# A one-core attention and gated-feed-forward kernel: two subtractions move between VectorE's two maxima, a row's transfer moves from SyncE to ScalarE, and the last stage adds its parts at other times

### What does this kernel compute?

```python
xn = layernorm(x)                                  # x: (8, 256, 512) float32
c_q, c_kv = xn @ Wq_down, xn @ Wkv_down            # latent 64
q_c, k_c, v_c = (c @ W).reshape(b, s, 128, 4)      # 128 heads of 4 content columns
q_r = (xn @ Wq_rope).reshape(b, s, 128, 64)        # 64 more columns of q for each head
k_r = xn @ Wk_rope                                 # shared by all heads
scores = (q_c . k_c + q_r . k_r) / sqrt(68)
s = (softmax(scores) @ v_c).reshape(b, s, 512) @ Wo
g = silu(qlora(silu(qlora(xn, w1q)) * qlora(xn, w3q), w2q))   # hidden 1376, rank 2, weights tiled 4 times
out = x + s * g
```

### Which lines change?

- The content rows of a turn are held as four blocks. Before, ScalarE wrote block 0, VectorE block 2, and GpSimd copied block 0 into 1 and 3. Now ScalarE writes blocks 1 and 2 in one instruction and VectorE blocks 0 and 3 in one; GpSimd's two copies and its waits for them are gone. ScalarE's is issued in step 1 of a turn in place of step 0, VectorE's in step 3 between the two maxima in place of the end of step 0.
- VectorE's remainder (the low part of one tile of probabilities) is issued one body later: at the beginning of step 0, and in step 2 between the two maxima, in place of the end of every odd step.
- The transfer of `mrow` is issued by ScalarE between its two exponentials, in place of SyncE.
- Two turns of the first group run ahead of the projection and not within it.
- In the last stage GpSimd adds two parts per output tile, alternating with the residual, and normalises after the chunk. The high and low parts of the attention output are made at tiles 8 to 10 of the same chunk's feed-forward, no longer tile by tile in the chunk before (chunk 0: at tiles 3 and 4). The first chunk's parts load earlier, into free tiles.

```diff
@@ scalar
-                nc.scalar.activation(content[parity % 2][:, 0, :], c_in[64:128, :], ACT.Copy).then_inc(ct_hi, 1)
+                nc.scalar.activation(content[parity % 2][:, 1:3, :], twice(c_in), ACT.Copy).then_inc(ct_hi, 1)
...
+                rows = k % 2 and at.live(k - 3) and (not ending or k == STEPS + 1)
+                if rows and not ending:
                     max_row(at, k - 3, ob[0:16, 1, 0:128])
                 if at.live(k - 4) and k - 4 < STEPS:
                     exponentials(at, k - 4, 0)
+                if rows:
+                    if ending:
                         max_row(at, k - 3, sx[0:16, 0, 0:128])
+                    p = (k - 3) // 2
+                    act.wait_ge(mrow_ready, at.g * (STEPS // 2) + p + 1)
+                    act.dma_start(slot1[KC:KC + 1, 2 * (p % 2):2 * (p % 2) + 2, :, :, :].bitcast(F32),
+                                  mrow[:, p % 2, :].bitcast(F32)).then_inc(mrow_in[p % 2], 16)
+                if at.live(k - 4) and k - 4 < STEPS:
                     exponentials(at, k - 4, 1)
...
-                if s == (2 if at.first and k < NS else 0) and k < STEPS and at.live(k + NS):
+                if s == (2 if at.first and k < NS else 1) and k < STEPS and at.live(k + NS):
                     content_hi(k // NS + 1, at.turn(k) + 1)
@@ vector
-                nc.vector.tensor_tensor(c[:, 2, :], c_in[64:128, :], c[:, 0, :], ALU.subtract).then_inc(ct_lo, 1)
+                nc.vector.tensor_tensor(c[:, 0:4:3, :], twice(c_in), c[:, 1:3, :], ALU.subtract).then_inc(ct_lo, 1)
...
+                split = k % 2 == 0 and at.live(k - 5) and at.split(k - 5)
+                if split and k % NS == 0:
+                    remainder(at, k - 5)
...
-                    for half in range(2):
-                        maxima(at, k - 1, half)
-                if k % NS == (2 if at.first and k < NS else 0) and k < STEPS and at.live(k + NS):
-                    content_lo(k // NS + 1, at.turn(k) + 1)
-                if k % 2 and at.live(k - 4) and at.split(k - 4):
-                    dve.wait_ge(hi_done[1][1], at.pairs(k - 4))
-                    nc.vector.tensor_tensor(pw[:, k % NS, 1, 1], pf[:, 3], pw[:, k % NS, 1, 0],
-                                            ALU.subtract).then_inc(lo_done[1][1], 1)
+                    maxima(at, k - 1, 0)
+                    if split and k % NS == 2:
+                        remainder(at, k - 5)
+                    if k % NS == 3 and k < STEPS and at.live(k + 1):
+                        content_lo(k // NS + 1, at.turn(k) + 1)
+                    maxima(at, k - 1, 1)
@@ sync
-                if k % 2 and at.live(k - 3) and not (at.last and k > STEPS):
-                    max_rows(at, k - 3)
@@ last stage, ScalarE and VectorE
-                if starting(c) and m == 3:
-                    for kt in range(KD):
-                        output_hi(0, kt)
+                if m in (8, 9):
+                    for kt in (0, 1) if m == 8 else (2, 3):
+                        output_hi(c, kt)
...
-                if starting(c) and m in (3, 4):
-                    for kt in (0, 1) if m == 3 else (2, 3):
-                        output_lo(0, kt)
+                if m in (9, 10):
+                    for kt in (0, 1) if m == 9 else (2, 3):
+                        output_lo(c, kt)
```

More of the change, by code:

```diff
@@ L94, in wait, with blocks_of, twice @@
         eng.wait_ge(semaphore, value)
+def blocks_of(c):
+    return c[64:128, :].rearrange("p (i n) -> p i n", i=4)
+def twice(c_in):
+    return c_in[64:128, :].unsqueeze(1).broadcast_to([64, 2, CH])
 def load_w(sp, w_stage, wq_rope, g, s, w_staged):
@@ L143, in attn_ffn_layer @@
         ct_lo = sem("ct_lo")
-        ct_copy = sem("ct_copy")
         w_staged = [sem(f"w_staged{s}") for s in range(2)]
@@ L175, in attn_ffn_layer @@
                            xh, xl, kc, krlh, c_in, ident, w_stage, wh, wl, wq_rope, w_staged, w_hi, w_ready, probs, stage,
-                           stored, c_loaded, ct_hi, ct_lo, ct_copy, lora_raw, pre, mk, own, xn_even, xs_sum)
+                           stored, c_loaded, ct_hi, ct_lo, lora_raw, pre, mk, own, xn_even, xs_sum)
             parts = attention(nc, sb, sem, at_sems, passed, xh, xl, kc, krlh, c_in, probs, w_stage, wh, wl, wq_rope,
                               w_staged, w_hi, w_ready, ident, unit, pf, pw, v_dram, c_dram, o_dram, stored, c_loaded, ct_hi, ct_lo,
-                              ct_copy, pre, *first[5:])
+                              pre, *first[5:])
         ends = finish(nc, sb, at_sems, passed, sem, x_tok, xh, xl, parts[5], lora_raw, mk, ident, stored, s_dram, o_dram, r_dram, wo, w1qT, b1T, w3qT,
@@ L221, in project_inputs @@
                    xh, xl, kc, krlh, c_in, ident, w_stage, wh, wl, wq_rope, w_staged, w_hi, w_ready, probs, stage,
-                   stored, c_loaded, ct_hi, ct_lo, ct_copy, lora_raw, pre, mk, own, xn_even, xs_sum):
+                   stored, c_loaded, ct_hi, ct_lo, lora_raw, pre, mk, own, xn_even, xs_sum):
     NTL = CH // 128
@@ L394, in gpsimd @@
             pool.wait_ge(w_ready, NS)
[L395 to L399, removed]
             blocks_summed(NC - 1)
@@ L451, in scalar @@
                     act.wait_ge(c_loaded, 32)
-                    nc.scalar.activation(kc[64:128, 0:CH], c_in[64:128, :], ACT.Copy).then_inc(ct_hi, 1)
+                    nc.scalar.activation(blocks_of(kc)[:, 1:3, :], twice(c_in), ACT.Copy).then_inc(ct_hi, 1)
         def vector(dve):
@@ L548, in vector @@
                     dve.wait_ge(ct_hi, 1)
-                    nc.vector.tensor_tensor(kc[64:128, 2 * CH:3 * CH], c_in[64:128, :], kc[64:128, 0:CH],
+                    nc.vector.tensor_tensor(blocks_of(kc)[:, 0:4:3, :], twice(c_in), blocks_of(kc)[:, 1:3, :],
                                             ALU.subtract).then_inc(ct_lo, 1)
@@ L624, in attention @@
 def attention(nc, sb, sem, at_sems, passed, xh, xl, kc, krlh, c_in, probs, w_stage, wh, wl, wq_rope, w_staged, w_hi,
-              w_ready, ident, unit, pf, pw, v_dram, c_dram, o_dram, stored, c_loaded, ct_hi, ct_lo, ct_copy, pre, store_tile, empty_tile, raise_up):
+              w_ready, ident, unit, pf, pw, v_dram, c_dram, o_dram, stored, c_loaded, ct_hi, ct_lo, pre, store_tile, empty_tile, raise_up):
     KC = 64 + 3 * HD * PH
@@ L646, in attention @@
         vt = sb(ctx, "vt", [128, 3, 4 * PH * NS * HD], BF16)
-        content = [c[64:128, :].rearrange("p (i n) -> p i n", i=4) for c in (kc, kx)]
+        content = [blocks_of(c) for c in (kc, kx)]
         krh = kc[0:64, :]
@@ L746, in content_split @@
             hold(sp, passed, ct_lo, at.turn(k) + 1)
-            hold(sp, passed, ct_copy, 2 * at.turn(k) + 2)
         def first_content(sp):
@@ L755, in sync @@
         def sync(sp, head, tail):
[L756 to L760, removed]
             def copy_queries(at, k):
@@ L838, in body @@
                         pool.wait_ge(k1_filled, k + 3)
[L839 to L850, removed]
                 if at.live(k - 4) and k - 4 < STEPS:
@@ L907, in planes @@
                             ins.then_inc(vx_ready, 2)
[L909 to L914, removed]
             def refill(g, s):
@@ L948, in body @@
                     act.wait_ge(ct_lo, 1)
-                    act.wait_ge(ct_copy, 2)
                     act.wait_ge(slot_zeroed, 1)
@@ L969, in body @@
                 ending = at.last and k > STEPS
-                if k % 2 and at.live(k - 3) and not ending:
+                rows = k % 2 and at.live(k - 3) and (not ending or k == STEPS + 1)
+                if rows and not ending:
                     max_row(at, k - 3, ob[0:16, 1, 0:128])
@@ L973, in body @@
                     exponentials(at, k - 4, 0)
-                    if ending and k == STEPS + 1:
+                if rows:
+                    if ending:
                         max_row(at, k - 3, sx[0:16, 0, 0:128])
[L976 to L979, removed]
+                    p = (k - 3) // 2
[3 more added lines that the diff above has]
+                if at.live(k - 4) and k - 4 < STEPS:
                     exponentials(at, k - 4, 1)
@@ L1034, in content_lo, with remainder @@
                 dve.wait_ge(ct_hi, t + 1)
-                nc.vector.tensor_tensor(c[:, 2, :], c_in[64:128, :], c[:, 0, :], ALU.subtract).then_inc(ct_lo, 1)
+                nc.vector.tensor_tensor(c[:, 0:4:3, :], twice(c_in), c[:, 1:3, :], ALU.subtract).then_inc(ct_lo, 1)
+            def remainder(at, k):
+                dve.wait_ge(hi_done[1][1], at.pairs(k))
+                nc.vector.tensor_tensor(pw[:, k % NS, 1, 1], pf[:, 3], pw[:, k % NS, 1, 0],
+                                        ALU.subtract).then_inc(lo_done[1][1], 1)
             def maxima(at, k, half):
@@ L1157, in project @@
                 for c in range(KD):
-                    if c == 2 and k % NS == 0 and at.live(k - 2 * NS):
+                    if c == 2 and k % NS == 0 and at.live(k - 2 * NS) and at.split(k - 2 * NS):
                         turn(at, k - 2 * NS)
```

(61 more changed lines are left out.)

### What does the profiler show before the change?

One profiled execution on the slowest core, in us unless ns is written; L12 is line 12 of the kernel. 1 busy time (PEld: TensorE's weight loads), 2 busy tenths in 40 slices (PEclk: granted clock), 3 DMA queues, 4 the chain that ended last, 5 costly groups with the idle time before them and its releaser, 6 DMA issues.

```text
span 2046.7 us, 41685 instructions
## 1 busy us (share of the span) xinstructions
PE 1883.9 (92%) x12538; PEld 1479.3 (72%) x12538; DVE 1457.1 (71%) x1510; ACT 1386.3 (68%) x1884; POOL 1411.2 (69%) x1470
## 2 busy tenths in 40 slices
PE   9899999999999989998999999999999999887898
PEld 7777777777777767777777777777777777664666
DVE  8567777777776767677777777777767676565555
ACT  5557777777777777777777777777777776543222
POOL 5318787878778787878787878787877878104452
PEclk9999999999999999999999999999999999998999
DMA  8744444444444444444444444444444444555442
GB/s 262 205 92 109 92 107 91 104 96 99 102 100 91 94 104 91 108 93 110 90 106 91 105 96 99 102 100 104 93 99 90 108 92 99 138 125 162 146 134 72
DMA packets 186536, 225.23 MB, mean 110 GB/s; under 512 B 59710, under 2 KB 113758, under 8 KB 186462
## 3 DMA queue, kind: packets, MB, share of 16 engines
q1 hardware_dynamic: 186438, 224.57, 46.8%
q10 hardware_dynamic: 48, 0.03, 0.0%
HBM read 61.26 MB, written 35.65 MB: 47 GB/s over the span
## 4 chain that ended last, share of the span: by engine, by line
PE 38%; DVE 15%; DMA 15%; issue 13%; SPq 12%; POOL 2%; ACT 1%; DVEq 0%; ACTq 0%; POOLq 0%
PE st L1129 11%; DMA slot<-mrow 10%; PE pj L1163 8%; PE sx L1142 7%; DVE slot L1049 6%; PE ob L1095 6%; DVE mx L1041 6%; PE ob L1163 3%; SPq L740 2%; SPq L790 2%; DMA x_raw_h<-o_scratch 2%; SPq L736 2%; DVE kx L1035 1%; DVE pw L1063 1%; SPq L99 1%
## 5 line engine op out<-in xcount | busy, mean ns | idle before, releaser
L866 POOL TENSOR_TENSOR pw<-pf,pw 128x1024 f16<-128x1024 f32 x348 | 791.9, 2290 | 253.9 <-ACT pw L1022 214.0
L1041 DVE TENSOR_REDUCE mx<-sx 128x4 fp32r<-128x1024 f32 x512 | 627.1, 1225 | 450.0 <-PE sx L1142 445.2
L1129 PE MATMUL st<-slot,k 128*128 128x512 f32 x1024 | 418.2, 408 | 55.5 <-DMA slot<-mrow 47.0
L1013 ACT ACTIVATE pf<-st 128x1024 f32<-128x1024 f32 x464 | 446.5, 1011 | 33.0 <-PE st L1129 30.7
L1142 PEld LDWEIGHTS sx<-k,slot 88*128 88x128 f32 x2048 | 307.4, 191 | 165.6 <-DVE mx L1041 112.6
L1022 ACT ACTIVATE pw<-pf 128x1024 f16<-128x1024 f32 x348 | 355.2, 1055 | 93.0 <-PE ob L1095 82.3
L1142 PE MATMUL sx<-k,slot 88*128 88x256 f32 x2048 | 344.6, 291 | 75.5 <-DVE mx L1041 58.8
L1129 PE MATMUL st<-slot,krlh 128*128 128x512 f32 x1024 | 405.9, 396 | 0.0
L957 ACT ACTIVATE slot<-ob 64x512 fp32r<-64x512 f32 x256 | 151.6, 592 | 218.6 <-PE ob L1163 215.5
L1129 PEld LDWEIGHTS st<-slot,k 128*128 128x128 f32 x1024 | 194.3, 190 | 122.9 <-issue 82.6
L1129 PEld LDWEIGHTS st<-slot,krlh 128*128 128x128 f32 x1024 | 195.1, 191 | 36.3
(11 more groups left out here) (246 smaller groups left out, 2575.9 us busy)
## 6 DMA issues: line engine op xcount, KB each, us to landing
slot<-slot SPq DMA_DIRECT2D x256, 256.0 KB, 3.1
k<-kc SPq DMA_DIRECT2D x256, 128.0 KB
w_stage<-in_Wq_rope SPq DMA_DIRECT2D x64, 256.0 KB, 4.5
o_scratch<-o_sb SPq DMA_DIRECT2D x256, 64.0 KB
c_scratch<-stage SPq DMA_DIRECT2D x32, 256.0 KB, 3.1
c_in<-c_scratch SPq DMA_DIRECT2D x128, 64.0 KB, 2.2
k<-kc SPq DMA_DIRECT2D x128, 48.0 KB
k<-kx SPq DMA_DIRECT2D x128, 48.0 KB
```

The lines of the kernel that those rows point to most:

```text
L866: nc.gpsimd.tensor_tensor(pw[:, s, kt, 1], pf[:, 2 * odd + kt], pw[:, s, kt, 0], ALU.subtract).then_inc(lo_done[kt][odd], 1)
L1013: nc.scalar.activation(dst, st[:, kt], ACT.Exp, scale=SCALE).then_inc(exp_done, 1)
L1041: nc.vector.tensor_reduce(mx[:, p, lo:lo + 4], sx[:, :, :].rearrange("p a (b k) -> p (a b) k", b=2), axis=AX.X, op=ALU.max).then_inc(red_d ...
L1129: last = nc.tensor.matmul(st[:, kt, h, :].rearrange("p (e n) -> p e n", e=PH), kk, q[:, s, :, h, :], start=(n == 0), stop=(n == 1))
```

### How long did it take before?

| what | value |
|---|---|
| median of 3 runs (lowest to highest) | 2048.97 us (2047.34 to 2050.12) |
| profiled execution: time / span | 2049.55 / 2046.7 us |
| granted TensorE clock, mean | 0.986 |
| busy PE / VectorE / ScalarE / GpSimd | 1883.9 / 1457.1 / 1386.3 / 1411.2 us |
| 345 to 1000 us (attention): PE busy | 607.6 of 655 us |
| 1860 to 2047 us (last stage): PE busy | 161.6 of 187 us |

### What did the forecast say?

PE was taken to bound the kernel, busy 1883.9 of 2046.7 us, leaving its idle time to win. 2049 less 35 (attention) less 11 (last stage) gave about 2003 us, 8 times in 10 between 1968 and 2042 us.

### What happened to the run time?

The edit saved 1.6% of the run time.

The changed kernel took 2016.08 us (median of 4 runs, 2011.28 to 2016.98), the kernel before 2048.15 us in the same series (2043.24 to 2050.12). The ratio is 0.9839, with a 95% interval of 0.9815 to 0.9863: 32 us less and inside the forecast range. But the two stages went opposite ways.

The account below looks back on a forecast made before the run.

Parts of the forecast that it names:

- about 35 of the 58.8 us of waiting for the maxima come back: Attention stage: moving VectorE's work behind its first maxima wins back about 35 us of PE's wait before the row scores.
- the two subtractions the forecast named: Attention stage: VectorE's content low part (2.12 us) and remainder (1.44 us), both said to delay the first maxima.
- the row's issue comes behind the first exponential and that its wait is unchanged: Attention stage: ScalarE issues the row after an exponential, half of 1.90 us; PE's 47.0 us wait was counted as unchanged.
- The strongest way to the other side: Row 1 us later in each of 127 transfers, PE's wait some 70 us longer, about 2075 us; slower overall had 0.13.
- GpSimd loses two copies a turn, which PE did not wait for: Attention stage: GpSimd's two content copies a turn go; PE did not wait for them, and no gain was counted.
- in the last stage nearly all of an 11.6 us stall goes: Last stage: PE's single wait for products VectorE holds back nearly vanishes with these at tiles 8 to 10, giving 11 us.

### Why was the prediction right in sign, and where it missed?

The time was forecast at 2003 us (1968 to 2042) and measured at 2016.1, 32 us less than before. The attention stage gave more than was forecast, and the last stage took time where it was to give some. That the sum came within 13 us is in part luck: the attention stage was to give 35 us and gave 52, the last stage was to give 11 and cost 20.

**Main cause.** The attention stage became 52 us shorter: with the last stage of the kernel before behind the new attention stage the kernel took 1995.8 us, against 2047.9. What this hangs on is that VectorE no longer subtracts content's low part ahead of the first maxima that PE waits for. With that one subtraction back in its old place, at its new size of two blocks, and ScalarE's instruction that feeds it back in step 0, the kernel took 2081.0 us, 65 us more than the changed kernel's 2016.1, and PE's wait for the maxima rose from 2.5 to 81.6 us. The place by itself is not the whole gain, though: with only VectorE's order changed (and ScalarE's content instruction, which moves with it), the kernel before went from 2050.4 to 2040.2 us. The place in the gap also lets the subtraction write two blocks without PE waiting for its maxima, and these two blocks are what replaces GpSimd's copies. Along this way the 52 us divide into about 10 for the order, 24 to 27 for content in two blocks without the copies, and 18 for issuing the row from ScalarE. They are differences of successive kernels, so that they add up is no further evidence, and in another order of the steps each could be worth something else.

**The forecast that about 35 of the 58.8 us of waiting for the maxima come back.** The mechanism was right: the wait fell to 2.5 us. The step that fails is taking a removed wait for won time. In the kernel with the order alone changed, the wait was gone as well (3.2 us), but PE stood 64.4 us for the row of maxima (47.0 before), 31.7 us at the values and 11.9 us at the transposition, and only 10 us of time were won. Of the two subtractions the forecast named, only content's is shown to matter: with the remainder alone back the kernel took 2021.5 us, which its interval does not separate from the changed kernel. The remainder between the maxima delays the second ones, and PE then waits 17.5 us for them at the transposition, in 28 places; with the remainder back, this wait was gone.

**The forecast that the row's issue comes behind the first exponential and that its wait is unchanged.** The reason was wrong. ScalarE's queue issues the transfer 0.03 us after the row is written, while the exponential runs. SyncE did it 0.34 us after on average, and over 0.5 us late in 30 of 121 cases; in an instance followed in the trace it had issued a weight load first. With the row back on SyncE the changed kernel took 2033.8 us, 18 us more, and PE's wait for the row was 64.7 us. The size came out near by luck: 47.0 us before, 37.9 and 48.0 in two profiles of the new attention stage. The move did not leave the wait alone; it took back what the new order of VectorE had added to it (64.4 us with the order alone changed). The strongest way to the other side that the forecast named, a row 1 us later each time, had the sign of this reversed.

The Trainium skill ("Trainium Kernel Development and Optimization", Key Constraints) says that transfers issued from several engines' queues run on the same DMA engines, and that issuing from several at once saves only the time of issuing. The traces agree: from issue to landing the row's median was 2.3 us before, and 2.5 and 3.3 us in two profiles of the new attention stage, so the transfer itself became no shorter; what went was the delay ahead of the issue.

**The forecast that GpSimd loses two copies a turn, which PE did not wait for.** As a reading of the kernel before this is not contradicted: ahead of the values, PE's waits that the profile gives to no other engine were 0.3 us there. As a forecast that the copies' going is worth nothing it is in doubt. The kernel with the order alone changed, which keeps the copies, took 2040.2 us. The changed kernel with the row issued by SyncE, which has none, took 2033.8 us with a last stage that costs 20.3 us; that leaves 24 to 27 us between their attention stages. In the traces 23 us of this lie between the first and the 127th row of maxima, and none in the first group, where the two early turns are. But content in two blocks lies between these kernels as well, and the copies were not taken out by themselves. With the order alone changed, PE's unnamed waits ahead of the values, which are the ones that could be for GpSimd, were only 6.8 us, in 7 places; in one of them PE started the values 0.21 us after GpSimd's last low part ended, having stood 1.34 us. The values' wait for the low parts of the queries, which VectorE makes, fell from 31.7 to 15.0 us. How the gain divides stays open.

**The forecast that in the last stage nearly all of an 11.6 us stall goes.** The stall did go: PE's waits for these products fell from 11.6 to 2.4 us. The step that fails is counting this as the whole effect. The stage was to give 11 us and costs 20.3 us. The low parts of the output now come at tiles 9 and 10, behind VectorE's products for the last tiles, and PE is done with its own part of these tiles before VectorE is. The output product, which the kernel before could start while VectorE was finishing those tiles, now waits for them: 32.6 us in four stalls of up to 9.0 us. The kernel before had 8.8 us of waits there, and the new attention stage with the old last stage 6.6 us. After one stall of 8.2 us PE's granted clock was 0.50 for 4 us, the lower level, with 9 matmuls started where the next 4 us had 20. The forecast looked at the one wait that the move removes and not at what stands where the work moves to.

### What carries over to other kernels?

Work that an engine does ahead of what another engine waits for belongs in a gap where it waits itself, but a wait removed is time won only if the next ones in line (here the row's transfer and the low parts that the values need) go with it. A small transfer on the critical chain can be issued by the engine that makes its data, since a shared queue delays it by what it happens to be issuing; here that was worth 18 us once the wait ahead of it was gone. Before moving work to a later place, look at what the consumer did during that time: it may have been filling it with what it must now wait for.

### What did the runs show of the hardware?

How long VectorE's subtraction for content's low part took depended on where it stood, and in the instance followed on what GpSimd did beside it. These are its lines in the kernel before (one block), in the changed kernel with it and the remainder back in their old places (two blocks), and in the changed kernel (two blocks, between the maxima); after the count come the shortest, median and longest duration in ns.

```profile
L1035 DVE TENSOR_TENSOR kx<-c_in,kx x32: 689/2119/2128, 84.9 to 1772.7; 64x512 fp32r<-64x512 f32 x32
```
```profile
L1014 DVE TENSOR_TENSOR kx<-c_in,kx x32: 1221/2650/2659, 86.7 to 1785.2; 64x1024 fp32r<-64x1024 f32 x32
```
```profile
L1014 DVE TENSOR_TENSOR kx<-c_in,kx x32: 1222/1674/2728, 92.7 to 1732.2; 64x1024 fp32r<-64x1024 f32 x32
```

In its old place one block took three times its shortest time in the median, and two blocks little more than one. So the size alone did not tell what the subtraction cost there, and in the gap two blocks took less (1674 ns) than one did before (2119 ns).

In an instance with two blocks in the old place, GpSimd's two subtractions of probabilities ran from 1006.16 to 1010.42 us, and VectorE's subtraction, begun at 1008.85, ended at 1011.50, about one unhindered duration after GpSimd's end. The Trainium skill ("SBUF — State Buffer", Who interferes with whom) says that a VectorE instruction with two SBUF inputs contends with a GpSimd instruction that reads SBUF, and that the order of issue decides which of two is blocked. This instance agrees: 1010.42 and 1.22 make 1011.64 us, and it ended at 1011.50.
